# Layer 1's q products ahead of its attention, and one more mask step by identity products

## The edit

In layer 1 the products q2 and q3 are no longer among the maxima inside the attention: all four q products, and the products v1, v2 and v3 of layer 3's context, stand ahead of it, with 12 early maxima (before: 10) between their chunks from the 13th chunk on. q2 and q3 wait in parts of the buffer `at`, and are written to the stacked operand when units 1 and 3 end. Score steps 1, 4 and 6 of each unit add the mask by identity products (before: 2 and 5), the other five by ScalarE's copy (before: six); the mask is split for that in two halves of two key tiles each, the second half behind the last q product. The `maxT` of an early unit comes one maximum later than before in all layers but for the last of layer 0, and in layers 2 and 3 the last early unit's opens the fill. In layer 3 the bias of the last product is added after `up1`.

```diff
@@ -115,18 +115,17 @@
 
 
 WOVEN = ("q0 q1 v0 q2 v1 q3 v2 v3",
-         "q0 q1 v3 v1",
+         "q0 q1 v3 q2 q3 v1 v2",
          "q0 k1 q2 q1 k2 k3 q3",
          "k0b q0 v4 k1 q1 k1b k2b q2 k2 v5 v6 q3 v7")
-FIRST = (15, 15, 12, 20)
-EARLY = (16, 10, 16, 16)
-
-Q1_AT = (30, 65)
+FIRST = (15, 12, 12, 20)
+EARLY = (16, 12, 16, 16)
+
 K3_AT = (3, 5)
 FILL = ((3, 3, 4, 3, 4, 4, 2, 3, 4, 4, 0, 0, 0, 0, 0, 0),
-        (6, 5, 4, 5, 4, 5, 4, 5, 4, 4, 4, 5, 4, 5, 4, 5, 4, 4, 4, 5, 4, 4, 4, 5, 4, 4, 2, 0, 0, 0, 0, 0),
-        (3, 4, 3, 3, 4, 4, 3, 3, 2, 4, 1, 0, 0, 0, 0, 0),
-        (0, 0, 0, 2, 3, 2, 2, 1, 2, 0, 2, 1, 3, 3, 2, 2, 2, 1, 2, 2, 3, 1, 0, 0, 0, 0, 0, 0, 0, 0, 0, 0))
+        (4, 4, 4, 4, 4, 4, 4, 4, 4, 4, 4, 4, 4, 4, 4, 4, 4, 4, 5, 4, 4, 4, 5, 4, 4, 4, 5, 0, 0, 0, 0, 0),
+        (4, 4, 3, 3, 4, 4, 3, 3, 2, 4, 1, 0, 0, 0, 0, 0),
+        (1, 0, 0, 2, 3, 2, 2, 1, 2, 0, 2, 1, 3, 3, 2, 2, 2, 1, 2, 2, 3, 1, 0, 0, 0, 0, 0, 0, 0, 0, 0, 0))
 
 
 
@@ -151,10 +150,16 @@
         return [("maxT", n, u)] if (u, j, t, h) == [p for p in pairs if p[0] == u][-1] else []
 
     def early(count):
-        return [[("emax", n, *p)] + closes(*p) for p in pairs[:count]]
+        out, closing = [], []
+        for p in pairs[:count]:
+            out.append([("emax", n, *p)] + closing)
+            closing = closes(*p)
+        if n == 0:
+            out[-1] += closing
+        return out
 
     def late(count):
-        out = []
+        out = closes(*pairs[count - 1]) if n else []
         for u, j, t, h in pairs[count:]:
             second = ("max", n, u, j + 2, t, h) if n == 1 else ("max", n, u, j, t + 1, h)
             out += [("max", n, u, j, t, h), second] + closes(u, j, t, h)
@@ -184,10 +189,7 @@
     elif n == 1:
         done = EARLY[n]
         steps = turns_between([("xT", 1, "x", c) for c in range(NC)], [v(0, 3)])
-        first_unit = len([p for p in pairs if p[0] == 0])
-        steps += in_parts(woven, early(done)[:first_unit], FIRST[n])
-        steps += [s for piece in early(done)[first_unit:] for s in piece]
-        steps += [("part", v(2, 3), c) for c in range(NC - 1)] + [v(2, 3)]
+        steps += in_parts(woven, early(done), FIRST[n]) + [("mask_split", 1)]
     elif n == 2:
         done = EARLY[n]
         steps = [("aT", 0), ("aT", 1)]
@@ -206,7 +208,7 @@
 
     groups = [(u, kt) for u in range(L.units) for kt in range(L.kt)]
     fill = late(done)
-    for place, step in {1: [(Q1_AT[0], q(2)), (Q1_AT[1], q(3))], 3: [(K3_AT[0], k(3)), (K3_AT[1], k(3, 1))]}.get(n, []):
+    for place, step in {3: [(K3_AT[0] + 1, k(3)), (K3_AT[1] + 1, k(3, 1))]}.get(n, []):
         fill.insert(place, step)
     counts = FILL[n]
     assert sum(counts) == len(fill)
@@ -234,16 +236,16 @@
         steps += [("norm", n, "mid")]
         if n == 0:
             steps += [("k", 1, 0, 0)] + [v(t, 1) for t in range(NT)]
-        steps += [("xT", n, "mid", c) for c in range(NC)] + [("biased", n, "down")]
+        steps += [("xT", n, "mid", c) for c in range(NC)] + ([("biased", n, "down")] if n == 0 else [])
         if n == 0:
             steps.append(("ctx_in",))
         for i, name in enumerate(MLP_ORDER):
             f = int(name[-1])
             steps += [("up", n, f, m) for m in range(NC)] if name[:2] == "up" else [("down", n, f)]
-            if n == 0 and name == "up1":
-                steps.append(("norm", 2, "ctx"))
+            if name == "up1":
+                steps.append(("norm", 2, "ctx") if n == 0 else ("biased", n, "down"))
             if n == 0 and name == "down1":
-                steps.append(("mask_split",))
+                steps.append(("mask_split", 0))
             if n == 0 and name == "down2":
                 steps.append(("mask_in",))
         steps.append(("mlp_out", n))
@@ -330,15 +332,14 @@
 SINDEX = {s: i for i, s in enumerate(SCORE_STEPS)}
 MASKED_FROM = SINDEX[("score", 1, 0, 0)]
 MASKED_STEPS = [s for s in SCORE_STEPS if s[1] == 1]
-BY_PRODUCT = (2, 5)
-SPLIT_TILES = sorted({s // 2 for s in BY_PRODUCT})
+BY_PRODUCT = (1, 4, 6)
 EMAX_STEPS = [s for s in STEPS if s[0] == "emax"]
 EINDEX = {s: i for i, s in enumerate(EMAX_STEPS)}
 SPLIT = {s[1] for s in STEPS if s[0] == "part"}
 
 
 
-PARTS_OF = ((0, 1, 2, 3, 4, 5), (0, 1), (0, 1, 4), (0, 1, 2, 3, 4, 5))
+PARTS_OF = ((0, 1, 2, 3, 4, 5), (0, 1, 0, 6, 7), (0, 1, 4), (0, 1, 2, 3, 4, 5))
 
 
 
@@ -360,7 +361,8 @@
 
 STACKS_AT = {("k", 0, 1, 0): (), ("k", 0, 2, 0): (), ("k", 0, 3, 0): (),
              ("q", 0, 0): (("q", 0, 0), ("k", 0, 1, 0)), ("q", 0, 1): (("q", 0, 1), ("k", 0, 2, 0)),
-             ("q", 0, 2): (("q", 0, 2), ("k", 0, 3, 0))}
+             ("q", 0, 2): (("q", 0, 2), ("k", 0, 3, 0)),
+             ("q", 1, 2): (), ("heads", 1, 1): (("q", 1, 2),), ("q", 1, 3): (), ("heads", 1, 3): (("q", 1, 3),)}
 
 
 
@@ -434,13 +436,13 @@
         at_high = over("at_high", [P, NC, S], wide_at + NC * S * 4)
         at_low = over("at_low", [P, NC, S], at_at)
         k_late = [over("k_late0", [P, 4, S], ctx_at + NC * S * 4), over("k_late1", [P, 4, S], ctx_at)]
+        parts += [(at[:, c, :], at_high[:, c, :].bitcast(F32)) for c in (2, 3)]
         hid_high = over("hid_high", [P, 2, NC, S], pt_at)
         hid_low = over("hid_low", [P, 2, NC, S], wide_at)
         mask_raw = over("mask_raw", [P, NC, S], qs_at, F32)
-        mask_high = over("mask_high", [P, len(SPLIT_TILES), S], qs_at + NC * S * 4)
-        mask_low = over("mask_low", [P, len(SPLIT_TILES), S], qs_at + (NC + 2) * S * 4)
+        mask_high = [over(f"mask_high{i}", [P, 2, S], qs_at + (2 * i + 1) * NC * S * 4) for i in range(2)]
+        mask_low = [over(f"mask_low{i}", [P, 2, S], qs_at + ((2 * i + 1) * NC + 2) * S * 4) for i in range(2)]
         vone = over("vone", [P, NT, 4, 64], qs_at + 2 * NC * S * 4, F32)
-        split_tiles = mask_raw[:, SPLIT_TILES[0]:SPLIT_TILES[-1] + 1, :]
         whole = [denT, rden]
         rec1 = sb("rec1", [P, S // 32, 2])
 
@@ -504,7 +506,7 @@
         norm_done = sem("norm_done")
         var_done, rstd_done = sem("var_done"), sem("rstd_done")
         hi_done, lo_done = sem("hi_done"), sem("lo_done")
-        split_stacked = [sem(f"split_stacked{i}") for i in range(2 + PTB)]
+        split_stacked = [sem(f"split_stacked{i}") for i in range(4 + PTB)]
         krows_in, rows1_in = sem("krows_in"), sem("rows1_in")
         krow3_in = [sem(f"krow3_in{i}") for i in range(UB)]
         values1_out, joined = sem("values1_out"), sem("joined")
@@ -971,10 +973,11 @@
                         pool.wait_ge(x_scaled, 2 * t + 1)
                         nc.gpsimd.tensor_tensor(x[:, t, :], x[:, t, :], row["beta1"], ALU.add).then_inc(x_scaled, 1)
                     elif step[0] == "mask_split":
-
-                        pool.wait_ge(mask_high_done, 1)
-                        nc.gpsimd.tensor_tensor(mask_low[:, :, :], split_tiles, mask_high[:, :, :].bitcast(F32), ALU.subtract
-                                                ).then_inc(mask_low_done, 1)
+                        i = step[1]
+
+                        pool.wait_ge(mask_high_done, i + 1)
+                        nc.gpsimd.tensor_tensor(mask_low[i][:, :, :], mask_raw[:, 2 * i:2 * i + 2, :],
+                                                mask_high[i][:, :, :].bitcast(F32), ALU.subtract).then_inc(mask_low_done, 1)
                     elif step[0] == "at" and step[2] < LAYERS[step[1]].units - 1:
                         n, c, count = step[1], at_chunk(step), LAYERS[step[1]].queries
 
@@ -1156,15 +1159,14 @@
                                                     stop=n != 1 or s not in BY_PRODUCT,
                                                     skip_group_check=n == 1 and s not in BY_PRODUCT)
                         if n == 1 and s in BY_PRODUCT:
-                            if u == 0 and s == BY_PRODUCT[0]:
+                            if u == 0:
 
                                 pe.wait_ge(gate_set, 1)
-                                pe.wait_ge(mask_low_done, 1)
-                            tile = SPLIT_TILES.index(kt)
+                                pe.wait_ge(mask_low_done, kt // 2 + 1)
                             for a in range(2):
                                 o = score_banks[:, 2 * (i % 2) + a, :]
-                                nc.tensor.matmul(o, ident_r[:, :], mask_high[:, tile, :], start=False, stop=False)
-                                last = nc.tensor.matmul(o, ident_r[:, :], mask_low[:, tile, :], start=False, stop=True)
+                                nc.tensor.matmul(o, ident_r[:, :], mask_high[kt // 2][:, kt % 2, :], start=False, stop=False)
+                                last = nc.tensor.matmul(o, ident_r[:, :], mask_low[kt // 2][:, kt % 2, :], start=False, stop=True)
                         last.then_inc(score_full, 1)
                     elif kind == "pv" and n == 1:
                         u, kt = step[2:]
@@ -1276,9 +1278,14 @@
                         act.wait_ge(ctx_in_part[c], 16)
```

(16 more changed lines are left out.)

## The program it belongs to

```python
q = hidden_state @ Wq + bq            # x: B=4, 512 x 512; 32 heads of 16
k = encoder_hidden_state @ Wk + bk    # 8 key heads of 16, each for 4 query heads
v = encoder_hidden_state @ Wv + bv
scores = jnp.einsum('bkgld,bksd->bkgls', q, k) * scale
scores = scores + encoder_attention_mask[:, :, None, :, :]
attn = jax.nn.softmax(scores, axis=-1)
out = jnp.einsum('bkgls,bksd->bkgld', attn, v)
out = out @ Wo + bo + hidden_state    # then a layer norm
...
```

## The kernel as it stood

| | |
|---|---|
| time, median of two runs | 794.45 us (780.91 and 807.99) |
| the profiled execution's own time | 778.02 us |
| its span on the slowest core (core 5) | 775.8 us (cores: 755.6 to 775.8) |
| mean granted TensorE clock, core 5 | 0.945 (cores: 0.942 to 0.968) |
| TensorE matmul busy | 678.8 us (87%) |
| VectorE busy | 434.3 us (56%) |
| ScalarE busy | 375.8 us (48%) |
| GpSimd busy | 159.9 us (21%) |
| ScalarE's mask copies of layer 1 (line 1264) | 48, from 285.0 to 437 us |

### One profiled run, no edit

One profiled execution on the slowest core, in us unless ns is written; L12 is line 12 of the kernel. 1 busy time (PEld: TensorE's weight loads), 2 busy tenths in 40 slices (PEclk: granted clock), 3 DMA queues, 4 the chain that ended last, 5 costly groups with the idle time before them and its releaser, 6 DMA issues.

```text
span 775.8 us, 10158 instructions; the slowest of 8 cores (755.6 to 775.8 us)
## 1 busy us (share of the span) xinstructions
PE 678.8 (87%) x3648; PEld 430.7 (56%) x3648; DVE 434.3 (56%) x820; ACT 375.8 (48%) x507; POOL 159.9 (21%) x140
## 2 busy tenths in 40 slices
PE   6787999899999868889887888969999889997798
PEld 4565434778888633333332466733357666554687
DVE  4747672657632376675765263945434743753673
ACT  4602665053341527777798525256534225753541
POOL 2213321103012710010141011727111211310100
PEclk9889999989999968999999899989999999999799
DMA  8395300193314501020300123780005636100440
GB/s 262 70 203 123 116 1 3 34 290 139 109 74 144 176 15 42 2 57 1 110 2 2 32 73 88 160 240 2 2 2 153 147 102 203 42 3 1 166 160 28
DMA packets 38479, 69.35 MB, mean 89 GB/s; under 512 B 3358, under 2 KB 6111, under 8 KB 38432
## 3 DMA queue, kind: packets, MB, share of 16 engines
q1 hardware_dynamic: 23120, 38.83, 19.8%
q10 hardware_dynamic: 15312, 29.89, 11.7%
HBM read 40.75 MB, written 0.52 MB: 53 GB/s over the span
## 4 chain that ended last, share of the span: by engine, by line
PE 58%; DVE 19%; DMA 8%; ACT 7%; issue 5%; POOL 1%; SPq 1%; ACTq 0%; DVEq 0%; POOLq 0%
PE bank L1005 8%; PE bank L1006 7%; PE bank L1007 7%; PE score_banks L1154 6%; PE bank L1123 5%; PE bank L1205 5%; DVE mcol L1533 5%; PE bank L1207 4%; ACT pt L1358 4%; PE bank L1184 3%; PE score_banks L1246 3%; PE score_banks L1247 3%; PE score_banks L1248 3%; DVE bank L1547 2%; DMA w<-in_down 2%
## 5 line engine op out<-in xcount | busy, mean ns | idle before, releaser
L1358 ACT ACTIVATE pt<-score_banks 128x1024 f32<-128x1024 f32 x160 | 159.6, 1019 | 94.5 <-PE score_banks L1154 81.8
L1550 DVE TENSOR_REDUCE mcol<-bank 128x1 f32<-128x512 f32 x96 | 64.6, 686 | 48.4 <-PE bank L1123 47.7
L1547 DVE CUSTOM_DVE_ANT_0 bank<-bank,wide 128x512 f32<-128x512 f32 x108 | 73.4, 708 | 31.3 <-PE bank L1123 30.8
L1320 ACT ACTIVATE w_high<-w 128x512 fp32r<-128x512 f32 (+1 forms) x116 | 67.1, 615 | 39.7 <-DMA w<-in_down 11.5
L1005 PE MATMUL bank<-x_high,w_high 128*128 128x512 f32 (+1 forms) x208 | 76.7, 369 | 4.5 <-ACT rden L1380 2.7
L1006 PE MATMUL bank<-x_high,w_low 128*128 128x512 f32 (+1 forms) x208 | 74.9, 360 | 0.0
L1007 PE MATMUL bank<-x_low,w_high 128*128 128x512 f32 (+1 forms) x208 | 74.5, 358 | 0.0
L1533 DVE TENSOR_REDUCE mcol<-score_banks 128x2 f32<-128x1024 f32 x48 | 56.7, 1223 | 25.1 <-PE score_banks L1113 25.1
L741 POOL TENSOR_TENSOR w_low<-w,w_high 128x512 fp32r<-128x512 f32 (+1 forms) x44 | 53.6, 1235 | 74.2 <-ACT w_high L1320 73.8
L932 POOL TENSOR_TENSOR part_full<-part_full,part_high 128x512 fp32r<-128x512 f32 (+1 forms) x21 | 26.4, 1260 | 181.6 <-ACT part_high L1340 181.6
L741 DVE TENSOR_TENSOR w_low<-w,w_high 128x512 fp32r<-128x512 f32 x72 | 50.9, 736 | 17.6 <-ACT w_high L1320 17.3
(11 more groups left out here) (171 smaller groups left out, 1255.1 us busy)
## 6 DMA issues: line engine op xcount, KB each, us to landing
w<-in_up ACTq DMA_DIRECT2D x7, 1024.0 KB, 7.2
ks<-part_high SPq DMA_DIRECT2D x24, 256.0 KB, 4.2
w<-in_down ACTq DMA_DIRECT2D x6, 1024.0 KB, 5.4
ks<-pt SPq DMA_DIRECT2D x18, 256.0 KB, 4.1
w<-in_o ACTq DMA_DIRECT2D x4, 1024.0 KB, 9.7
qs<-part_high SPq DMA_DIRECT2D x14, 256.0 KB, 3.8
ks<-part_full SPq DMA_DIRECT2D x12, 256.0 KB, 4.6
w<-in_q ACTq DMA_DIRECT2D x3, 1024.0 KB, 5.7
```

What stands on the lines that cost most here:

```text
L1320: nc.scalar.activation(high_of[SLOT[i]][:, c, 0:width(i)], weight_slot(i)[:, c, :], ACT.Copy).then_inc(w_high_done, 1)
L1358: nc.scalar.activation(pt[:, i % PTB], score_banks[:, 2 * (i % 2):2 * (i % 2) + 2, :], ACT.Exp, scale=L.scale).then_inc(exp_done, 1)
L1547: nc.vector.tensor_tensor_reduce(bank[:, :], bank[:, :], wide[:, 0, t, :], 1.0, LOWEST, ALU.add, ALU.max, col).then_inc(free_of(step), 1)
```

## Expected

No single engine was taken to fill layer 1's attention (TensorE 42.4, ScalarE 46.3 of 53 us busy). Gains of 3 + 6 + 2 = 11 us off an undisturbed 781 us gave 770 us, range 758 to 784 us.

## Timing with the edit

The edit cost 3.4% of the run time.

| | before | after |
|---|---|---|
| time, median | 778.67 us (10 runs) | 804.57 us (11 runs) |
| ratio after / before, 95% interval | 1 | 1.0338 (1.0311 to 1.0365) |
| span of the profiled execution | 775.8 us (core 5) | 803.0 us (core 3) |
| first to last exponential of layer 1, median of eight cores | 150.3 us | 180.7 us |
| last exponential of layer 1 to the end, median of eight cores | 331.6 us | 330.4 us |

The kernel became 3.4% slower, about 26 us. All of it lies in layer 1's attention, which takes 30 us longer; its first exponential begins at 283.8 us (median of the cores) where it began at 284.4.

What follows compares the result with a forecast made beforehand.

Steps and rivals of the forecast that it cites:

- The q products fit into the idle time ahead of the attention: Before layer 1's attention, 255 to 285 us: two q products fill idle TensorE slots (6.8 us idle), stretch 3 us shorter.
- The base of the sum, 781 us: Whole kernel: the undisturbed time of 781 us, from which the forecast gains of 11 us were taken.
- TensorE's load in the attention stays as it was: Layer 1's attention: 9.7 us of q products leave, 32 identity products come, about 10 us as they overlap.
- ScalarE's load falls by eight copies, and this and fewer waits are worth 6 us: Layer 1's attention: 8 of 48 mask copies go, 8.2 us of ScalarE; TensorE's waits and ScalarE's hold shrink 6 us together.
- TensorE's waits on maxima shrink: Layer 1's attention: TensorE's 10.5 us of waits on maxima shrink, as part of the 6 us term.
- Closing transposes deferred by one maximum are worth about 2 us: Layers 0, 2 and 3 too: closing transposes, waiting 0.7 us each for maxima, go behind one more maximum; about 2 us.
- The way named to the slower side, 789 us: Layer 1's attention: TensorE the true limit, clock low, identity products 15 us against 10, first score some microseconds later; 789 us.

## Review

### Why the prediction of 770 us was wrong

**The main cause.** The change costs 3.4% because it opens two standstills of TensorE in most units of layer 1's attention, and the granted clock is lower where they stand. The first: score step 2 lost its identity products (a product step is a score step that gets its mask by them; they were steps 2 and 5 and became 1, 4 and 6). While VectorE takes the sums of a finished unit and frees no bank of maxima, those products had been TensorE's work; without them it stands for 1.8 to 2.4 us. The second: the new dealing of the maxima puts the transpose of a unit's maxima so late that its DMA is not done when the unit's first scores are due, 1.2 to 1.6 us; before, only the last unit had such a wait. With one product step moved back from 1 to 2 the kernel took 788.09 us, 1.0090 of the kernel before; with the transposes moved back alone 785.46 us, 1.0086; with neither 804.57 us, 1.0338; with both 0.9899 of the kernel before. Each of the two thus costs 1.9 to 2.5%: the step 2.5% (1.0338 to 1.0090) or 1.9% (1.0086 to 0.9899), the transposes 2.5% (1.0338 to 1.0086) or 1.9% (1.0090 to 0.9899).

The traces say the same of the attention alone. From the first to the last exponential of layer 1 (median of eight cores) it took 150.3 us before, 180.7 after the change, 163.5 with the step moved back, 163.4 with the transposes moved back and 149.9 with both: the two places make up the whole 30 us. The rest of the change, its third product step included, earns next to nothing there, then, and most of the 1.0% below the kernel before lies elsewhere. Behind the attention it is 3.1 us less (328.5 us to the end, before: 331.6); where the remainder lies is not shown, as the trace of the kernel before is from another chip.

**Step by step.**

- *The q products fit into the idle time ahead of the attention.* Right, and they cost nothing there: TensorE is busy for 28.94 of 30 us at a clock of 1.00, where it was 23.24 us at 0.81. That this would shorten the stretch by 3 us was too much: the first exponential comes 0.6 us earlier (median of eight cores). The base of the sum, 781 us, was 2 us high as well (778.67).
- *TensorE's load in the attention stays as it was.* Right as an amount: over six of the eight units (median of eight cores) busy time by clock, an estimate of the work at full clock, is 91.2 us before and 90.8 after (97.1 us busy at 0.94, 115.1 at 0.79).
- *ScalarE's load falls by eight copies, and this and fewer waits are worth 6 us.* The copies went (49.3 to 41.1 us of work), but this is the step that failed. I took the attention as a sum of loads and did not ask where in a unit a product step stands. In place of 6 us less the attention took 30 us more, and ScalarE's exponentials wait 73.0 us for TensorE where they waited 27.1. In the kernel before, moving a product step from 2 to 1, with loads unchanged, cost 1.3%, and 12 us of the attention (150.3 to 162.1). Nor does the term come out where both standstills are gone: with eight copies fewer than before the attention is 0.4 us shorter (149.9).
- *TensorE's waits on maxima shrink.* The wrong way: 10.5 us became 20.5. I read the 0.9 us of the longest wait as slack to be had; it was short because the identity products of step 2 covered VectorE's work at the unit's end: in the kernel before with nothing but that product step moved, the longest wait was 3.2 us and the sum 21.3.
- *Closing transposes deferred by one maximum are worth about 2 us.* Behind the attention the kernel gained 1.2 us (median of eight cores, 331.6 to 330.4), which no run tried by itself; in the other five runs with the changed later layers the end came after 327.9 to 330.7 us. Inside layer 1 the same transposes come later through `FILL`, and I did not follow that list to its place: it is the second standstill.
- *The way named to the slower side, 789 us: identity products cost 15 us against 10 that the q products give, the clock stays low, a later closing delays the first score.* The side was right, the way was not. With both standstills removed the third product step costs 6 us of the attention (143.9 us with two, 149.9 with three), about what the change without it earns there (150.3 to 143.9): the products do weigh about as much as what the change takes away, and not 5 us more. With the late transposes in place it costs more, 788.09 us (steps 2, 4 and 6) against 774.63 (2 and 5). The first score was not delayed (first exponential 0.6 us earlier). The low clock was named, but as the reason for dear products and not as what comes with standstills.

**The clock.** Of the 30 us that six units became longer (116.9 to 146.8, medians of eight cores), 12 are TensorE's added idle time and 18 added busy time for the same work; the second part goes with the clock, 0.79 in place of 0.94. Four windows in succession of the kernel after, the first with a standstill of 1.8 us:

```profile
336.00:340.00 4.00, 2.06 (x8) 0.81 (x5) 3.66 (x10) 3.73 (x4) 1.27 (x1) 0.88 0.64 141
340.00:344.00 4.00, 4.00 (x13) 1.25 (x14) 2.14 (x6) 0.00 (x0) 0.00 (x0) 0.50 0.33 125
344.00:348.00 4.00, 3.49 (x9) 1.53 (x8) 1.43 (x5) 2.15 (x3) 0.00 (x0) 0.50 0.00 2
348.00:352.00 4.00, 4.00 (x14) 1.53 (x14) 1.52 (x4) 1.48 (x2) 1.26 (x1) 0.50 0.00 0
```

TensorE stands, then works through 12 us at half clock (1.2 GHz), 87 to 100% busy, and ScalarE waits for it. The Trainium skill, page "TensorE: Matmul & The Clock Gate", section "HAM oscillation — how this bites in real kernels", describes a kernel that waits for a DMA in every pass of its loop and starts each next pass at half clock, and advises to restructure the loop so that TensorE keeps its full clock. The trace agrees in that the clock is 0.79 with both standstills and 0.94 with neither, though the waits here are of at most 2.4 us on the core shown, and those of that kernel about 3 to 5 us.

What stays open: no run held the clock fixed, so how much of the loss the standstills alone would cost is read from the sums above, not tried. Nor does the clock follow the standstills alone. With steps 2 and 5 and late transposes six units ran at 0.81, with six waits over 1 us and 19.3 us idle, as little as before (19.7); in the kernel before with one product step moved they ran at 0.89, with seven such waits and 28.2 us idle. The first of the two still took only 774.63 us; it has a third fewer identity products to get through.

### What to carry to other kernels

Where one engine must stop feeding another at a fixed point of a loop, look for what the starved engine does meanwhile: that work, costly as it looks in a sum of loads, fills a gap there, and moving it can open a hole (here 12 us of the attention for one product step, with loads unchanged). Counts of work that balance say nothing on it; follow the list of steps around the points where one engine waits for a third (a unit's end, a DMA ahead of the next unit), and keep the distance between a store and its use when the list is dealt anew. A short longest wait (0.9 us) can mean that something covers it.

### What the runs showed of the hardware

That waits of at most 2.4 us, eleven over 1 us in six units of some 25 us, go with half clock for about half of the time (0.76 over those units on core 3) was not expected: TensorE's work, an estimated 91 us at full clock, then takes 120 us busy. In the kernel before, with one wait over 1 us in those units (1.6 us, core 5), the clock is 0.94 and the same work takes 98 us.
